# Second layer: output bias and the adapter product's high part copied by ScalarE, store of tile 61 behind the last turns

**Trace summary.** How to read it: one execution, slowest core, us unless ns; L and a number is a source line. 1 busy time by engine, 2 the same in 40 slices (tenths; PEclk the granted TensorE clock), 3 DMA queues, 4 the chain that set the end, 5 groups by cost and what they waited for, 6 DMA issues and landing times.

```text
span 1932.6 us, 35254 instructions
## 1 busy us (share of the span) xinstructions
PE 1895.6 (98%) x12180; PEld 1594.5 (83%) x12180; DVE 1531.4 (79%) x3564; ACT 451.0 (23%) x1081; POOL 486.4 (25%) x318
## 2 busy tenths in 40 slices
PE   9999999999999999999999999999999999999997
PEld 7999998999999999999977777677667677677674
DVE  7676667687778777786665789888988988988987
ACT  4111111112211212111111122322323223222221
POOL 2335555451110111101122211221221221211221
PEclk9999999999999999999999999999999999999999
DMA  7555554543334333343266664555455555455453
GB/s 230 176 186 172 165 182 149 158 136 111 108 111 129 118 111 108 116 129 105 83 219 206 191 206 151 165 176 156 161 177 149 163 176 176 143 170 165 154 153 112
DMA packets 215790, 297.34 MB, mean 154 GB/s; under 512 B 98534, under 2 KB 154856, under 8 KB 214892
## 3 DMA queue, kind: packets, MB, share of 16 engines
q1 hardware_dynamic: 215084, 295.06, 48.5%
q10 hardware_dynamic: 576, 0.80, 0.1%
HBM read 165.73 MB, written 113.25 MB: 144 GB/s over the span
## 4 chain that ended last, share of the span: by engine, by line
PE 83%; DVE 10%; issue 3%; SPq 1%; ACT 1%; DMA 1%; DVEq 0%; ACTq 0%
PE bank_g L1545 13%; PE bank_g L1546 13%; PE bank_g L1547 13%; PE bank_y L1653 8%; PE bank_g L1713 7%; PE bank_g L1717 7%; PE bank_g L1715 7%; PE bank_y L1526 3%; PE bank_y L1637 2%; DVE rq L1354 2%; PE bank_g L1576 1%; PE bank_g L1577 1%; PE bank_g L1575 1%; DVE val L1350 1%; PE bank_g L1685 1%
## 5 line engine op out<-in xcount | busy, mean ns | idle before, releaser
L1545 PE MATMUL bank_g<-w0h,st_h 128*128 128x384 f32 (+1 forms) x1536 | 521.5, 340 | 4.8 <-DVE ring L1285 2.6
L1546 PE MATMUL bank_g<-w0l,st_h 128*128 128x384 f32 (+1 forms) x1536 | 516.1, 336 | 0.0
L1547 PE MATMUL bank_g<-w0h,st_l 128*128 128x384 f32 (+1 forms) x1536 | 515.5, 336 | 0.0
L942 POOL TENSOR_TENSOR obuf<-obuf,bias_sb 128x512 f32<-128x512 f32 x124 | 187.9, 1535 | 668.7 <-DMA obuf<-x_scratch 668.7
L1545 PEld LDWEIGHTS bank_g<-w0h,st_h 128*128 128x128 f32 x1536 | 288.2, 188 | 20.8 <-issue 18.9
L1546 PEld LDWEIGHTS bank_g<-w0l,st_h 128*128 128x128 f32 x1536 | 288.4, 188 | 0.0
L1547 PEld LDWEIGHTS bank_g<-w0h,st_l 128*128 128x128 f32 x1536 | 288.2, 188 | 0.0
L833 POOL TENSOR_TENSOR ring<-ring,b_base_sb 128x1024 f32<-128x1024 f32 x63 | 151.2, 2412 | 494.9 <-PE bank_y L1526 457.4
L1653 PE MATMUL bank_y<-wq,rqt 128*128 128x512 bf16 x992 | 227.9, 383 | 2.9 <-DMA rqt<-rq 2.9
L1653 PEld LDWEIGHTS bank_y<-wq,rqt 128*128 128x128 bf16 x992 | 92.7, 99 | 123.5 <-issue 19.2
L1713 PE MATMUL bank_g<-w1h,st_h 128*128 128x512 f32 (+1 forms) x452 | 182.7, 404 | 0.0
(11 more groups left out here) (135 smaller groups left out, 2881.2 us busy)
## 6 DMA issues: line engine op xcount, KB each, us to landing
ring<-x SPq DMA_DIRECT2D x64, 512.0 KB, 4.3
x_scratch<-ring SPq DMA_DIRECT2D x64, 512.0 KB, 2.6
x1t_scratch<-x_blocks SPq DMA_DIRECT2D x256, 128.0 KB, 2.4
ring<-x1t_scratch SPq DMA_DIRECT2D x62, 512.0 KB, 5.6
obuf<-x_scratch SPq DMA_DIRECT2D x62, 512.0 KB, 3.7
out<-obuf SPq DMA_DIRECT2D x62, 512.0 KB, 4.4
b_stack<-b_split SPq DMA_DIRECT2D x384, 64.0 KB, 2.3
raw<-w1t SPq DMA_DIRECT2D x32, 256.0 KB, 3.3
```

Source lines behind the costliest of these rows:

```text
L942: last = pool.tensor_tensor(part, part, bias2_sb[:, half], ALU.add)
L1545: pe.matmul(to, st_h[:, rows], w0h[:, cols], start=(k == 0), stop=False)
L1546: pe.matmul(to, st_h[:, rows], w0l[:, cols], start=False, stop=False)
L1547: last = pe.matmul(to, st_l[:, rows], w0h[:, cols], start=False, stop=(k == KC - 1))
```

**Timings so far.**

| | us |
|---|---|
| median of 3 runs | 1942.28 (1937.94 to 1947.41) |
| the profiled execution | 1934.35, span 1932.6 |
| TensorE (PE) busy | 1895.6 (98%) |
| VectorE (DVE) busy | 1531.4 (79%) |
| GpSimd (POOL) busy | 486.4 (25%) |
| ScalarE (ACT) busy | 451.0 (23%) |
| of GpSimd: the 124 + 4 bias additions (L942) | 1.5 each, 187.9 for the 124 |

**Reference program.**

```python
x = x + L0_ffn(L0_cond(x, weights, ids0))

def L1_cond(x, ids1, base_weight, base_bias, lora_A_w, lora_B_w):
    result = einsum('bsd,od->bso', x, base_weight) + base_bias
    h = einsum('bsd,brd->bsr', x, lora_A_w[ids1])       # rank 16
    return result + einsum('bsr,bor->bso', h, lora_B_w[ids1])

def L1_ffn(inp, weight, bias, input_scale, weight_scale):
    x_q = (inp * (1.0 / input_scale)).astype(FP8)
    w_q = (weight * (1.0 / weight_scale)).astype(FP8)
    acc = x_q.astype(f32) @ w_q.astype(f32)
    return acc * (input_scale * weight_scale) + bias

x = x + L1_ffn(L1_cond(x, ids1, ...), ...)
```

**Patch.**

- GpSimd's `residual` goes. Instead, ScalarE divides the output bias once by the output scale, and copies it into the two PSUM banks of each tile's output product (`prime`); the product then accumulates on it. VectorE's `finish` waits for the DMA of the first layer's result itself.
- The two copies of the high part of the adapter product go from VectorE (`stack_h`) to ScalarE (`stack_high`). VectorE's low part is a step of its own (`stack_low`), later in its list.
- TensorE clears each of the banks once with a matmul. The last tile's output product goes to banks 22 and 2 of `bank_y`.
- The store of tile 61 is issued behind the three turns of the last tile.

The diff, cut to its core:

```diff
@@ -397,6 +401,14 @@
                 if t >= TILES - 2:
                     return ring[:, t - (TILES - 2) + 1, :]
                 return obuf[:, t % 2, :]
+
+            def out_banks(t):
+
+                if t == TILES - 1:
+                    return bank_22, bank_y[:, 2, :]
+                if t == TILES - 2:
+                    return bank_12, bank_t[:, :]
+                return banks_f
 
             def turned(operand, h):
 
...
@@ -1020,11 +1018,11 @@
                 tile(TILES - 1, False)
 
 
-                def turned_hi(t):
+                def turned_hi(t, halves=range(2)):
 
 
                     act.wait_ge(turned_loaded[t % QUAD], 16 * (t // QUAD + 1))
-                    for h in range(2):
+                    for h in halves:
 
                         act.wait_ge(st_used[h], TILES + t)
...
@@ -1066,6 +1064,16 @@
                         last = act.activation(to[:, j], a_raw[:, b, j, :].rearrange("p (k r) -> p k r", r=RANK), ACT.Copy)
                     last.then_inc(slot_done, 1)
 
+                def stack_high(t):
+
+                    act.wait_ge(masked_done, t + 1)
+                    if 1 <= t <= PLAIN:
+                        act.wait_ge(r_ps[1], t)
+                    elif t > PLAIN:
+                        act.wait_ge(lora_ps, 2 * (t - PLAIN))
+                    act.activation(ht[0:LR, :], h_masked[:, :], ACT.Copy).then_inc(h_hi_done, 1)
+                    act.activation(ht[2 * LR:3 * LR, :], h_masked[:, :], ACT.Copy).then_inc(ht_done, 1)
+
                 def left(t):
 
...
@@ -1095,33 +1103,65 @@
                     act.wait_ge(rounded_done, t - 1)
                     act.activation(val[t % 2][:, HALF:D], bank_21, ACT.Copy, scale=inv_in[:, :]).then_inc(snapped, 1)
 
+                def scale_bias():
+
+                    act.wait_ge(bias2_loaded, 16)
+                    act.wait_ge(s_scale, 4)
+                    act.activation(bias2_sb[:, :], bias2_sb[:, :], ACT.Copy, scale=inv_out[:, :])\
+                       .then_inc(bias_scaled, 1)
+                    act.wait_ge(bias_scaled, 1)
+
+                def prime(t):
+
+                    if t == 0:
+                        act.wait_ge(cleared, 1)
+                    elif t < TILES - 2:
+                        act.wait_ge(out_done[1], t)
+                    for h in range(2):
+                        if t >= TILES - 2 and h == 0:
+                            act.wait_ge(mixed, t - PLAIN + 1)
+                        if t >= TILES - 2 and h == 1:
+                            act.wait_ge(cleared, 3)
+                        act.activation(out_banks(t)[h], bias2_sb[:, h * HALF:(h + 1) * HALF], ACT.Copy)\
+                           .then_inc(primed, 1)
+
                 def pair(p):
                     n, a, b = OPERANDS * p, PLAIN + 2 * p, PLAIN + 2 * p + 1
+                    prime(a - 2)
                     seed_21(p)
                     high(n + 4)
                     seed_22(p)
                     high(n + 5)
+                    stack_high(a)
                     snap(a)
                     high(n + 6)
                     high(n + 7)
+                    prime(b - 2)
                     left(a)
                     high(n + 8)
                     snap(b)
                     if b + QUAD < TILES:
                         fill_slot(a + QUAD)
                         fill_slot(b + QUAD)
+                    stack_high(b)
                     if p < PAIRS - 1:
                         high(n + 9)
                         left(b)
                         high(n + 10)
 
+                stack_high(0)
                 value(0, 0)
                 turned_hi(1)
                 value(0, 1)
+                scale_bias()
                 for t in range(1, PLAIN - 1):
-                    turned_hi(t + 1)
+                    stack_high(t)
+                    turned_hi(t + 1, [0])
+                    prime(t - 1)
+                    turned_hi(t + 1, [1])
                     for g in range(2):
                         value(t, g)
+                stack_high(PLAIN - 1)
                 high(0)
                 high(1)
                 for g in range(2):
@@ -1134,11 +1174,13 @@
                 quarter = slice(0, HALF // 2)
                 act.wait_ge(val_done[0], TILES - 1)
                 act.activation(bank_11[:, quarter], bank_21[:, quarter], ACT.Copy).then_inc(seeded, 1)
+                prime(TILES - 2)
                 for q, bank in enumerate((bank_11, bank_21)):
                     part = slice(q * HALF // 2, (q + 1) * HALF // 2)
                     act.wait_ge(last_ps, q + 1)
                     act.activation(val[1][:, part], bank[:, part], ACT.Copy, scale=inv_in[:, :])\
                        .then_inc(last_val, 1)
+                prime(TILES - 1)
 
             @block.vector
             def _(dve):
...
@@ -812,6 +822,7 @@
                 for n, ks in enumerate(LAST_PARTS):
                     sp.wait_ge(rq_done, TILES + n)
                     turn_rq(rqt_last, ks).then_inc(rqt_last_in[n], 16)
+                store_out(TILES - 3)
                 store_out(TILES - 2)
                 for h in range(2):
                     half = slice(h * HALF, (h + 1) * HALF)
...
@@ -792,17 +805,14 @@
 
                     sp.wait_ge(op_lo, OPERANDS * (PAIRS - 1))
                     sp.wait_ge(h1_ps, TILES // QUAD)
-                    sp.wait_ge(x1b_done, a - 1)
                     load_x1(a)
                     turn_tile(b - 2)
 
                     sp.wait_ge(sum_done, 4 * PAIRS)
                     sp.wait_ge(op_lo, OPERANDS * (PAIRS - 1) + 5)
-                    sp.wait_ge(x1b_done, b - 1)
                     load_x1(b)
                     store_out(a - 2)
                     turn_tile(a)
-                    store_out(b - 2)
 
                 for t in range(PLAIN):
                     plain_tile(t)
...
@@ -933,21 +944,8 @@
                 for t in range(QUAD):
                     fill_slot(t)
 
-                def residual(t):
-
-                    pool.wait_ge(x1_loaded[t % 2], 16 * (t // 2 + 1))
-                    for h in range(2):
-                        half = slice(h * HALF, (h + 1) * HALF)
-                        part = out_tile(t)[:, half]
-                        last = pool.tensor_tensor(part, part, bias2_sb[:, half], ALU.add)
-                    last.then_inc(x1b_done, 1)
-
-                pool.wait_ge(x1_done[2], TILES)
-                pool.wait_ge(bias2_loaded, 16)
-                for t in range(TILES):
-                    if t < PLAIN:
-                        fill_slot(t + QUAD)
-                    residual(t)
+                for t in range(PLAIN):
+                    fill_slot(t + QUAD)
 
             @block.scalar
...
@@ -1367,14 +1410,17 @@
                         dve.wait_ge(mixed, t - PLAIN + 1)
                     quantize(t + 1, val[t % 2])
 
-                def finish(t, banks):
-
-                    dve.wait_ge(x1b_done, t + 1)
+                def finish(t):
+
+                    if t >= TILES - 2:
+                        dve.wait_ge(last_x1_loaded[t % 2], 16)
+                    else:
+                        dve.wait_ge(x1_loaded[t % 2], 16 * (t // 2 + 1))
                     for h in range(2):
                         half = slice(h * HALF, (h + 1) * HALF)
                         dve.wait_ge(f_ps[h], t + 1)
                         part = out_tile(t)[:, half]
-                        dve.scalar_tensor_tensor(part, banks[h], s_out[:, :], part, ALU.mult, ALU.add)\
+                        dve.scalar_tensor_tensor(part, out_banks(t)[h], s_out[:, :], part, ALU.mult, ALU.add)\
                            .then_inc(out_done[h], 1)
 
                 def stack_h(t):
@@ -1382,17 +1428,14 @@
                     r, n = t % QUAD, t + 1
                     part = slice(r * LR, (r + 1) * LR)
                     dve.wait_ge(h1_ps, t // QUAD + 1)
+                    if t >= 1:
+                        dve.wait_ge(ht_done, 2 * t)
                     dve.tensor_tensor(h_masked[:, :], bank_h[part, :], slot_mask[part, :], ALU.mult)\
                        .then_inc(masked_done, 1)
-                    dve.wait_ge(masked_done, n)
-
-                    if 1 <= t <= PLAIN:
-                        dve.wait_ge(r_ps[1], t)
-                    elif t > PLAIN:
-                        dve.wait_ge(lora_ps, 2 * (t - PLAIN))
-                    dve.tensor_copy(ht[0:LR, :], h_masked[:, :]).then_inc(h_hi_done, 1)
-                    dve.tensor_copy(ht[2 * LR:3 * LR, :], h_masked[:, :]).then_inc(ht_done, 1)
-                    dve.wait_ge(h_hi_done, n)
+
+                def stack_low(t):
+
+                    dve.wait_ge(h_hi_done, t + 1)
                     dve.tensor_tensor(ht[LR:2 * LR, :], h_masked[:, :], ht[0:LR, :].bitcast(F32), ALU.subtract)\
                        .then_inc(ht_done, 1)
...
@@ -1448,8 +1491,9 @@
                     if t >= 1:
                         quantize_tile(t - 1)
                     stack_h(t)
```

(60 more changed lines are left out.)

**Outcome.** The kernel now needs 1.4% less time.

| | before | after |
|---|---|---|
| median of 4 runs, us | 1943.63 (1937.94 to 1947.41) | 1915.36 (1911.77 to 1917.82) |
| ratio, 95% interval | | 0.9855 (0.9825 to 0.9886) |
| the profiled execution, us | 1934.35 | 1917.01 |

A forecast was written before the change was run, and what follows sets the result against it. The prediction took TensorE to bound the second layer, with only its waits to win: 11 us of waits for `ht` and about 5 us at the end sum to 16 us, from 1942 to 1926 us, range 1917 to 1938.

The forecast's parts named there:

- The wait that can be won: Second layer: TensorE's only repeated wait, for the adapter stack `ht`, 13.1 us in 20 waits.
- GpSimd's part in it: Second layer: GpSimd's bias additions were read as stretching the VectorE operations beside them; without them, shorter times everywhere.
- the two steps that were to shorten it: Moving both high copies of `ht` to ScalarE and removing GpSimd's bias additions, to win 11 of 13.1 us.
- 11 us of the 13.1 us of waits: Second layer: 11 of the 13.1 us that TensorE waits for `ht` taken as won.
- the 16 us of the sum: Whole kernel: 11 us of `ht` waits and about 5 us at the end, from 1942 to 1926 us.
- Taking the two copies from VectorE helps: Adapter stack: high copies took 0.87 and 1.20 us on VectorE; on ScalarE, earlier arrival should cover the longer low-part step.
- ScalarE has room for the bias copies: Second layer: two bias copies a tile, about 0.6 us each, fit ScalarE's 1.60 us idle time at no cost.
- About 5 us at the end: Last tile: store behind the turns, four matmuls after the last landing, which comes 1.8 us sooner; about 5 us won.
- The rival, that the bias copies ahead of the seed copies cost 0.6 us in each pair: TensorE waits 0.6 us more in each of 28 pairs, the 13.1 us stay: 1954 us; chance of slower 0.07.

**Why the forecast was too small.**

The forecast was faster, 1926 us; the median is 1915.36 us. The wait that can be won was named rightly, and so was GpSimd's part in it. The size of that wait was taken too small for the median, and one of the two steps that were to shorten it lengthens it.

**Main cause of the gain: GpSimd's additions of the output bias no longer lengthen VectorE's chain in front of the adapter stack.** In each pair VectorE finishes the projection of the first tile, rounds it in six operations, masks `h` of the second tile and makes its stack, for which TensorE then waits. With GpSimd idle this chain took 7.14 us (copies on VectorE) or 7.98 us (copies on ScalarE), and the stack was ready 1.67 or 0.85 us before TensorE could use it; so the chain may take 8.8 us, and up to there a pair is bound by TensorE at 28.34 us. Before, with the additions beside it, the chain took 9.16 us in the mean of the profiled execution and a pair 28.87 us. One pair of the kernel before, in the timeline:

```profile
1524.84 2.99 POOL L942 TENSOR_TENSOR obuf<-obuf,bias_sb 128x512 f32<-128x512 f32 x2 [18.23 <-DMA obuf<-x_scratch]
...
1526.61 1.77 DVE L1436 TENSOR_TENSOR s_even<-ring 128x512 f32<-128x512 f32 x1
1528.31 0.74 DVE L1445 SCALAR_TENSOR_TENSOR val<-bank_g,inv_in,val 128x512 f32<-128x512 f32 x1
...
1531.55 3.63 POOL L942 TENSOR_TENSOR obuf<-obuf,bias_sb 128x512 f32<-128x512 f32 x2 [3.72 <-DMA obuf<-x_scratch]
1531.87 2.17 DVE L1354 TENSOR_TENSOR rq<-val,power 128x1024 bf16<-128x1024 f32 x1
1534.07 1.40 DVE L1356 TENSOR_SCALAR power<-rq 128x1024 bf16<-128x1024 bf16 x1
...
1537.47 0.47 PE L1685 MATMUL bank_g<-b_stack,ht 98*128 98x512 f32 x1 [0.96 <-DVE ht L1396]
```

The steps that took 2.17 and 1.40 us beside GpSimd's additions took 1.22 and 0.43 us after the change; the chain is 1.9 us longer by them, it also began late (`s_even` took 1.77 us, 0.69 us after the change), and TensorE waits 0.96 us. The runs that bear it out: with the bias on ScalarE and the copies left on VectorE the kernel took 1913.4 us, the whole gain; with the store alone moved, and the bias left with GpSimd, 1937.25 us. With additions that nothing reads put back beside the changed kernel it took 1928.45 us (256 columns) and 1935.47 us (512 columns).

The Trainium skill, on the page "SBUF — State Buffer", section "Who interferes with whom", says that a VectorE instruction with two inputs in SBUF contends with a GpSimd instruction that reads SBUF, that copies, casts and tensor_scalar can too under conditions on their operands, that other instructions with at most one SBUF input do not, and that the later of the two waits for the earlier. The trace before agrees: `val<-bank_g,inv_in,val`, with one tensor input in PSUM, kept 0.74 to 0.75 us in every pair, while `s_even<-ring` (0.69 us alone) took up to 1.78 us. A cast of 0.21 us that began at 1902.28 us, during two additions that ran from 1900.97 to 1903.53 us, took 1.33 us, until they had ended.

Point by point:

- **The wait for the stack is what can be won in the pairs: right.** After the change TensorE was busy for 550.00 of 550 us of the pairs.
- **11 us of the 13.1 us of waits, subtracted from the median of 1942 us: the step that failed.** The 13.1 us were read from an execution of 1934.35 us, 8 us shorter than the median; with the store alone moved, another execution showed 20.6 us of this wait in the same loop. The waits of a trace belong to that trace's own time. 1934.35 less the 16 us of the sum is 1918, and 1917.01 was measured under the profiler. For the median, what the runs show in place of the 11 us is about 22 us: 28.3 less the 6.2 us of the store. The pairs of one trace come near it: 28 of 29.10 us with the store alone moved, against 28 of 28.34 us, are 21 us, although these two executions are only 14.8 us apart, as the second layer began 3.8 us sooner in the former. Part of the 22 us can be clock: the granted clock was 0.997 in the mean of the ten runs with the store moved and 0.999 in the four of the changed kernel, which is 4 us at most (an estimate, 0.002 of 1937 us). No trace of a median execution of the kernel before was taken, so for it the size of the wait is inferred.
- **Taking the two copies from VectorE helps: wrong.** The single pair that the prediction showed had them at 0.87 and 1.20 us, but that was GpSimd's doing; alone they take 0.21 and 0.22 us. Moved, they lengthen the chain by 0.84 us (7.98 against 7.14 us), because ScalarE's copies take 0.31 us each and the low part stands behind two more VectorE operations. With GpSimd's additions kept, this half of the change made the kernel slower, 1976.1 us against 1943.42 us; without them the chain stays below the 8.8 us.
- **ScalarE has room for the bias copies: right in the pairs.** They caused no wait there.
- **About 5 us at the end: right for the store, 6.2 us when moved alone** (ratio 0.9969, 0.9953 to 0.9985). In the traces part of it is clock: before, TensorE waited 7.0 us for the last turn, and its 14 matmuls then took 0.39 us each at a mean granted clock of 0.58; with the store moved alone the last six took 0.25 us each at 1.00. In the changed kernel's trace the copies cost something here: from the last mask to the end it took 24.5 us, and 22.2 us with the copies left on VectorE. ScalarE made the last tile's copies only after an earlier operation in its list that waited for TensorE, and VectorE's low part waited 2.7 us for that:

```profile
1889.69 0.29 DVE L1433 TENSOR_TENSOR h_masked<-bank_y,slot_mask 32x128 f32<-32x128 f32 x1
1892.40 0.29 ACT L1074 ACTIVATE ht<-h_masked 32x128 fp32r<-32x128 f32 x1
1892.72 0.28 DVE L1439 TENSOR_TENSOR ht<-h_masked,ht 32x128 fp32r<-32x128 f32 x1 [2.74 <-ACT ht L1074]
```

- **The rival, that the bias copies ahead of the seed copies cost 0.6 us in each pair: did not happen.**

That VectorE's final addition waited for GpSimd is no cause: in the pairs of the kernel before, VectorE stood idle for 0.6 us in all before its 76 final additions, and none of its listed waits there is for GpSimd, nor with the copies alone moved.

Additions that nothing reads, 512 columns wide, cost little with the copies on VectorE (1917.7 us): the chain was 8.58 us in the mean, just below the 8.8 us. They took 1.23 us each in place of 1.51 (1.04 at least in place of 1.27; they write bf16 in place of fp32), and GpSimd was busy beside the chain for 3.10 us a pair in place of 3.96; the shorter additions alone would bring 3.96 to about 3.2 us (an estimate). Open is what else sets how the two meet, 4.71 us in the execution with the store moved: the kernel before also held the load of the first layer's result until GpSimd had finished with the tile two before, and no run separates that.

**What to carry to other kernels.**

Look for the chain that ends in TensorE's wait and how much room it has, not for the operation that stands last in it: an operation stretched from 0.2 to 1.2 us points to the engine beside it, and the way to shorten it is to take that engine's work away. Waits read from one trace are subtracted from that trace's own time, and where they vary from execution to execution, the time after the change is better found from the floor than from a difference. The trace before already had it: TensorE was busy for 539.43 of 550 us, that is 28.3 us of each pair of 28.87 us, and 28.34 us is what a pair took after. Moving work to an idle engine that runs its list in order can lengthen a chain by the handover; it cost little here only because another part of the change had made room.

**What the runs showed of the hardware.**

- In proportion the smallest operations suffer most: casts of 32x128, 0.21 us alone, took up to 1.33 us beside an addition on GpSimd. The additions are stretched as well: pairs of them took 2.99 and 3.63 us, against 2.56 us in the end part of the trace.
- An addition of 128x512 on GpSimd took 1.27 us at least in the kernel before, which adds the bias to a loaded tile in fp32, and 1.04 us at least where it adds the bias to itself and writes bf16.
- 13 runs of the kernel before on one chip spread over 15 us (1937.27 to 1952.01), and 4 runs of the changed kernel over 6 us (1911.77 to 1917.82). That the waits make the spread is not shown: with additions of 256 columns put back, TensorE waited again and 4 runs spread over 1.6 us.
